# Causal self attentions of a fused perceiver: the mask product in bf16, and VectorE's order in the top-32 attention

## The chip, the cores and the metric

The kernel runs on one core of a Trainium2 chip, as one program that does four passes over the data. The metric is the device time in microseconds from start to end.

## What is computed

The reference is a small perceiver of four layers. Sixteen batches of 64 latent tokens with 128 features attend to a context of 1601 rows (cross attention), then to each other (self attention), then pass a feed-forward part; each part works on a layer norm of x and is added to x. Two of the self attentions are causal, with 16 heads of 8 features, and the change is in these:

```python
# a2: rotary, causal
att = jnp.einsum('bhqd,bhkd->bhqk', q, k) / scale
att = jnp.where(tril, att, -jnp.inf)
y = jnp.einsum('bhqk,bhkd->bhqd', jax.nn.softmax(att, axis=-1), v)

# a3: causal, softmax over the 32 largest scores of each row
scores = jnp.where(causal, -jnp.inf, jnp.einsum('bhqd,bhkd->bhqk', q, k) / math.sqrt(D_HEAD))
vals, idx = jax.lax.top_k(scores, 32)
masked = jnp.put_along_axis(jnp.full_like(scores, -jnp.inf), idx, vals, axis=-1, inplace=False)
out = jnp.einsum('bhqk,bhkd->bhqd', jax.nn.softmax(masked, axis=-1), v)
```

## The kernel before

One pass of the loop holds two pairs of batches: x is 128 rows (two batches of 64 tokens) by 2x128 columns. A pass runs fifteen stages one after another, each a block with a barrier of all engines at its start and end: cross0 twice, self attention a0 (not causal), experts, cross1 twice, a recurrence, experts, cross2, self attention a2 (causal), experts, cross3 twice, self attention a3 (`self_attention_top`), and a last quantised layer. Then the result is stored, the semaphores are cleared, and the next pass begins. Everything runs in f32 except parts of cross0.

Inside a block each engine has its own queue, in the order in which its function issues the instructions, and semaphores tie the queues together.

A stage begins with a layer norm (`LayerNorm`): VectorE takes statistics (L195 to L201), GpSimd the power (L211), VectorE scales each half of x (L204), TensorE turns both halves with two transposes (L218), and ScalarE copies them to `x_normed_T` (L225). TensorE's queue reaches the transposes only after what it was given ahead of them.

**`self_attention`** serves a0 (not causal) and a2 (causal). In a2 TensorE first puts the mask into the four banks of the scores: four products L866 of the identity `ident` (128x128) and the mask `causal`, repeated over 8 heads (512 columns), with `start=True, stop=False`. The mask is 0 or -1e30. Then come the transposes, the projections of q, k and their rotary partners (L873, eight records), the values (L879), and the scores (L889), which in a2 are added to the mask in the banks (`start=not causal`). VectorE forms q and k (L946 to L955), places the values (L967), waits for the scores and takes the row maxima and shifts in two halves (L977, L978). ScalarE takes the exponentials (L923); TensorE transposes them (L898), ScalarE moves them (L928), and TensorE weighs the values (L906).

**`self_attention_top`** is a3. Rows 32 to 63 of each batch ("high") may see more than 32 keys and need a choice of the 32 largest; rows 0 to 31 ("low") see at most 32 and need none. The mask is put into the banks by four quarters of 32 partitions, for each two high products of 512 columns (L1068) and two low ones of 256 columns (L1070). Then come the transposes, the projections (L1075), the values (L1081, L1084) and the scores L1097, first all high rows (`scored` 1), then all low rows (`scored` 2), 128 f32 products in all. An f32 product shows as two loads and two products in the trace.

ScalarE's queue: the copy of x_normed_T; the copy of the high scores (L1140, `copied`); after `shifted_low` the low exponentials (L1142, `expd_low`); 24 copies of the values (L1151, L1155); the exponentials of the first pair (L1160); the low probabilities (L1166); and the high ones (L1170).

VectorE's queue: q and k with bias (L1187), the queries (L1190), the output bias (L1193); it waits for `scored` 2, then takes maximum and shift of the low rows (L1196, L1197, `shifted_low`); it waits for `copied`, and then chooses. For each of the two pairs k it makes four turns of eight MAX8 (L1234) and eight MATCH_REPLACE8 (L1241), each turn taking out the eight largest. After the turn with number 2 of the first pair comes `divide_low` (sums L1211, reciprocals L1212, then L1204, which waits for TensorE's L1110), after the same turn of the second pair `divide_high(0)`. The sync queue loads the next pass's x and context at the start of a3's block (L2356 to L2369).

```python
            dve.wait_ge(scored.sem, scored.at(2))
            of = mxL.rearrange("p (g x) -> p g x", g=2)
            link(dve.tensor_reduce(of, psL, AX.X, ALU.max))
            dve.tensor_tensor(flat(eL), psL, of.unsqueeze(3).broadcast_to((P, 2, 8, HALF)),
                              ALU.subtract).then_inc(shifted_low.sem, 1)
...
            dve.wait_ge(copied.sem, copied.at(1))
```

Of the kernel before, what the change touches and what calls it, by code (L numbers as in the profile page):

```python
# [10 lines left out]
BF16 = mybir.dt.bfloat16  # L11
ACT = mybir.ActivationFunctionType
# [3 lines left out]
P = 128  # L16
# [806 lines left out]
assert SA_M + 4 * H <= EXPERTS0  # L823


def self_attention(nc, M, n, *, rope, biased, causal, scale, load=None):
# [9 lines left out]
    chain_c = M.count("sa_dve_chain")  # L836
    pre = n + "_"
# [18 lines left out]
    with nc.Block(no_gpsimd_drain=True) as block:  # L856
        if load is not None:
            @block.sync
            def _(sp):
                load(sp)  # L860

        @block.tensor
        def _(pe):
            if causal:
                for g in range(4):
                    pe.matmul(ps[:, 8 * g:8 * (g + 1), :], M.w("ident"),  # L866
                              M.w("causal").unsqueeze(1).broadcast_to((P, 8, T)), start=True, stop=False,
                              skip_group_check=True)
# [50 lines left out]
        def _(act):  # L919
            norm.on_scalar(act)  # L920
# [83 lines left out]
    expd.passed(2)  # L1004

# [11 lines left out]
assert TK_TOPS + 128 <= X_NEXT  # L1017


def self_attention_top(nc, M, n, *, scale, top, load):  # L1020
# [11 lines left out]
    chain_c = M.count("tk_dve_chain")  # L1032
    assert top == HALF
# [25 lines left out]
    with nc.Block(no_gpsimd_drain=True) as block:  # L1059
        @block.sync  # L1060
        def _(sp):
            load(sp)

        @block.tensor
        def _(pe):
            for b, hh, r in quarters:
                for g in range(2):
                    pe.matmul(psH[r, g], M.w("ident")[:, HALF:T], M.w("causal").unsqueeze(1).broadcast_to((P, 8, T)),  # L1068
                              start=True, stop=False, skip_group_check=True)
                    pe.matmul(psL[r, g], M.w("ident")[:, 0:HALF],  # L1070
                              M.w("causal")[:, 0:HALF].unsqueeze(1).broadcast_to((P, 8, HALF)),
                              start=True, stop=False, skip_group_check=True)
# [64 lines left out]
        def _(act):  # L1137
            norm.on_scalar(act)
# [42 lines left out]
        def _(dve):  # L1181
# [4 lines left out]
            for i, (dst, bias) in enumerate(((q, "bq"), (k_, "bk"))):  # L1186
# [7 lines left out]
            dve.wait_ge(scored.sem, scored.at(2))  # L1194
            of = mxL.rearrange("p (g x) -> p g x", g=2)
            link(dve.tensor_reduce(of, psL, AX.X, ALU.max))  # L1196
            dve.tensor_tensor(flat(eL), psL, of.unsqueeze(3).broadcast_to((P, 2, 8, HALF)),  # L1197
                              ALU.subtract).then_inc(shifted_low.sem, 1)
# [31 lines left out]
            for k in BOTH:  # L1230
                src = s
                for turn in range(top // 8):
# [11 lines left out]
                    if k == 0 and turn == 2:  # L1244
                        divide_low()
# [14 lines left out]
    for c in (formed, scored, shifted, expd):  # L1260
        c.passed(2)
# [1323 lines left out]
```

## Time and profile before

| | |
|---|---|
| median of 3 runs | 4670.45 us (4664.6 to 4676.9) |
| the profiled execution's own time | 4667.6 us |
| its span | 4666.2 us |
| mean granted TensorE clock | 0.894 |
| TensorE products, busy | 3586.1 us (77%) |
| VectorE, busy | 2757.8 us (59%) |
| ScalarE, busy | 2154.6 us (46%) |
| GpSimd, busy | 1093.2 us (23%) |

Busy times add the untouched stages to the touched ones, so they say little about a change in two short stages; the timeline of one pass does. In it, PE is TensorE's products, PEld its weight loads, DVE VectorE, ACT ScalarE, POOL GpSimd, PEq TensorE's sequencer. "issue" as the reason of an idle time means that the engine waited for nothing that the profile shows. [...] L12 is line 12 of the kernel before.

### The profile page before, as it was taken

The numbers are of one execution on the slowest core, as the hardware profiler recorded it, in microseconds if no ns is written. First come the engines' busy times: TensorE is split into PE (matmuls) and PEld (weight loads), VectorE is DVE, ScalarE is ACT, GpSimd is POOL, SyncE is SP. The second block draws the span as 40 slices with busy tenths as digits, with TensorE's granted clock in tenths as the row PEclk, the third lists the DMA queues.
The fourth block names the chain that finished last, engine by engine and source line by source line (L and its number), as shares of the span: only waits on it lengthen the run. The fifth ranks groups of instructions, "written<-read, shape, count | busy, mean of one in ns | idle before, by whom it ended". The sixth has DMA issues, their size and how long they took to land. (4 is left out here: it accounts for less than half of the span.)

```text
span 4666.2 us, 67864 instructions
## 1 busy us (share of the span) xinstructions
PE 3586.1 (77%) x25068; PEld 2540.1 (54%) x25068; DVE 2757.8 (59%) x6781; ACT 2154.6 (46%) x4170; POOL 1093.2 (23%) x705
## 2 busy tenths in 40 slices
PE   4776777899577678789857776789977767688996
PEld 3444545677345445577634544567754454366774
DVE  3885552466787654346678665435667855543665
ACT  2764442333485544233457454324436745432442
POOL 1544340000253433000035253200004524410000
PEclk9998998899698899789979898879988989897997
DMA  6540002010353001100145200200005510020001
GB/s 203 70 80 11 11 19 96 4 33 30 44 65 67 18 11 48 61 11 25 30 64 69 47 15 11 108 1 18 18 30 74 70 35 15 11 108 1 18 18 31
DMA packets 108133, 198.80 MB, mean 43 GB/s; under 512 B 9442, under 2 KB 84108, under 8 KB 105868
## 3 DMA queue, kind: packets, MB, share of 16 engines
q1 hardware_dynamic: 107788, 194.25, 18.6%
q8 instruction: 210, 3.44, 0.3%
q14 instruction: 135, 1.11, 0.1%
HBM read 141.23 MB, written 0.52 MB: 30 GB/s over the span
## 5 line engine op out<-in xcount | busy, mean ns | idle before, releaser
L211 POOL TENSOR_TENSOR stat<-stat,weights 128x2 f32<-128x2 f32 (+1 forms) x60 | 38.6, 643 | 2318.7 <-DVE stat L201 2186.9
L733 DVE TENSOR_SCALAR_CACHE_REDUCE arena<-scores_banks 128x1024 f32<-128x1024 f32 (+1 forms) x512 | 486.4, 987 | 40.5 <-PE scores_banks L544 39.8
L701 POOL TENSOR_TENSOR arena<-arena 128x1601 f32<-128x1601 f32 x120 | 431.8, 3598 | 322.1 <-DVE arena L746 322.1
L644 ACT ACTIVATE arena<-arena,small 128x1601 f32<-128x1601 f32 x256 | 418.9, 1636 | 135.7 <-DVE small L736 132.3
L1787 POOL TENSOR_TENSOR row_numbers<-row_numbers,weights 128x8 f32<-128x8 f32 (+1 forms) x224 | 368.1, 1645 | 387.1 <-DVE row_numbers L1832 384.5
L272 PE MATMUL scores_banks<-ctx_cols,arena 128*128 128x512 f32 (+3 forms) x1088 | 417.0, 535 | 37.7 <-PEq L2090 21.8
L298 PE MATMUL bank_d<-arena,ctx_rows 128*128 128x128 f32 (+3 forms) x3536 | 423.0, 277 | 4.3 <-DVE arena L2180 4.3
L298 PEld LDWEIGHTS bank_d<-arena,ctx_rows 128*128 128x128 f32 (+1 forms) x3536 | 405.3, 192 | 5.8 <-DVE arena L2180 5.8
L544 PE MATMUL scores_banks<-arena,weights 128*128 128x512 bf16 (+1 forms) x1024 | 262.6, 348 | 108.0 <-DVE arena L733 72.3
L272 PEld LDWEIGHTS scores_banks<-ctx_cols,arena 128*128 128x128 f32 (+1 forms) x1088 | 198.3, 194 | 255.9 <-issue 237.4
L1831 DVE TENSOR_REDUCE row_numbers<-weights 128x8 f32<-128x512 f32 (+1 forms) x224 | 152.7, 682 | 222.7 <-ACT weights L1714 209.6
L314 ACT ACTIVATE arena<-arena,small 128x1601 f32<-128x1601 f32 x136 | 222.5, 1636 | 111.6 <-DVE small L349 111.0
L343 DVE TENSOR_TENSOR arena<-scores_banks,arena 128x1601 f32<-128x1601 f32 x128 | 232.9, 1819 | 49.4 <-PE scores_banks L272 49.4
L1650 PE MATMUL bank_d<-arena,weights 128*128 128x128 f32 (+2 forms) x1792 | 228.1, 281 | 26.6 <-DVE small L1881 13.4
L1650 PEld LDWEIGHTS bank_d<-arena,weights 128*128 128x128 f32 (+2 forms) x1792 | 209.4, 191 | 65.8 <-DVE small L1881 39.9
L345 DVE CUSTOM_DVE_ANT_0 arena<-arena 128x1601 f32<-128x1601 f32 x128 | 234.0, 1828 | 4.4
L544 PEld LDWEIGHTS scores_banks<-arena,weights 128*128 128x128 bf16 x1024 | 68.0, 99 | 276.0 <-DVE arena L733 193.9
L225 ACT ACTIVATE x_normed_T<-bank_a 128x256 f32<-128x256 f32 (+1 forms) x52 | 18.2, 351 | 385.3 <-PE bank_a L218 385.3
L1734 ACT ACTIVATE arena<-arena,small 128x1665 f32<-128x1665 f32 x64 | 107.8, 1685 | 162.8 <-DVE small L1887 161.6
L1598 PE MATMUL scores_banks<-weights 128*128 128x512 f32 (+1 forms) x272 | 153.2, 647 | 30.5 <-DVE weights L1839 30.5
L324 ACT ACTIVATE arena<-bank_a 128x512 f32<-128x512 f32 (+1 forms) x188 | 95.7, 509 | 164.7 <-PE bank_a L283 164.7
L353 DVE RECIPROCAL small<-small 128x1 f32<-128x1 f32 x136 | 22.3, 164 | 248.2 <-ACT arena L314 248.2
(425 smaller groups left out, 7862.0 us busy)
## 6 DMA issues: line engine op xcount, KB each, us to landing
arena<-weights SPq DMA_DIRECT2D x256, 150.1 KB, 4.5
weights<-in_weights SPq DMA_DIRECT2D x8, 4096.0 KB, 12.9
ctx_cols<-in_ctxT SPq DMA_DIRECT2D x34, 800.5 KB, 7.4
ctx_rows<-in_ctx SPq DMA_DIRECT2D x34, 768.0 KB
arena<-weights SPq DMA_DIRECT2D x128, 100.1 KB, 4.6
arena<-in_experts SPq DMA_DIRECT2D x4, 3072.0 KB, 10.1
weights<-in_weights SPq DMA_DIRECT2D x1, 11791.0 KB, 43.0
arena<-in_ctxT SPq DMA_DIRECT2D x8, 800.5 KB
```

Of the source, the lines that this page charges most:

```text
L272: mm = pe.matmul(M.psS[r, a:a + m], queries, keys(b, a, m), start=True, stop=True)
L298: mm = pe.matmul(M.psD[:, r], values(b, j), pt[0:m, j * P + r.start:j * P + r.stop], start=(j == 0), stop=(j == len(tiles) - 1))
L314: act.activation(buf(u), buf(u), ACT.Exp, bias=col(0, u), scale=scale, accum_out=col(1, u)).then_inc(probs.sem, 1)
L343: dve.tensor_tensor(buf(u), ps, keep(u), ALU.mult).then_inc(used.sem, 1)
L345: link(dve.tensor_tensor_reduce(buf(u), buf(u), bias(u), 1.0, -3e38, ALU.add, ALU.max, col(2, u)))
L544: mm = pe.matmul(M.psS[:, a:e], unit_queries(u)[:, P * s:P * (s + 1)], stack(u)[:, a:e], start=True, stop=True)
L644: act.activation(buf(u, s), buf(u, s), ACT.Exp, bias=negmax_col(u, s), accum_out=first_total(u) if s == 0 else second_total(u)).then_inc(p ...
L701: pool.tensor_tensor(buf(u, 0), buf(u, 0), buf(u, 1), ALU.add).then_inc(weights.sem, 1)
L733: dve.tensor_scalar(buf(u, s)[:, a:e], M.psS[:, a:e], 1.0, None, ALU.mult, ALU.max, accum_out=max_col(u, s, p)).then_inc(used.sem, 1)
L1598: pe.matmul(key_bank(n)[0:m, :], lhs, M.w("x1_wk"), start=True, stop=True).then_inc(kproj.sem, 1)
L1650: mm = pe.matmul(M.psD[:, 0:P], rows[0:m, b, j, :], pt[0:m, j * P:(j + 1) * P], start=(j == 0), stop=(j == NK - 1))
L1787: pool.tensor_tensor(stat_cols(n, 1)[0:m], stat_cols(n, 0)[0:m], half[0:m, 0:8], ALU.pow).then_inc(rn.sem, 1)
```

## The change

The two causal stages put the mask into the banks with bf16 operands. At the start of the block ScalarE rounds `ident` and `causal` into the arena (`round_mask`, two activations of 128x128 and 128x64), and TensorE waits for both before its first mask product. The products keep their number, shape and order. In a3 VectorE's handling of the low rows becomes a function, `shift_low`, called after the first turn (turn 0) of the first pair instead of ahead of the choice, and `divide_low` moves from after turn 2 to after turn 3 of the first pair.

```diff
+def mask_operands(M, start):
+
+    return M.at(start, P // 2).bitcast(BF16), M.at(start + P // 2, T // 2).bitcast(BF16)
+
+
+def round_mask(act, M, start, done):
+    ones, mask = mask_operands(M, start)
+    act.activation(ones, M.w("ident"), ACT.Copy).then_inc(done.sem, 1)
+    act.activation(mask, M.w("causal"), ACT.Copy).then_inc(done.sem, 1)
...
             if causal:
+                ones, mask = mask_operands(M, SA_MASK)
+                pe.wait_ge(rounded.sem, rounded.at(2))
                 for g in range(4):
-                    pe.matmul(ps[:, 8 * g:8 * (g + 1), :], M.w("ident"),
-                              M.w("causal").unsqueeze(1).broadcast_to((P, 8, T)), start=True, stop=False,
-                              skip_group_check=True)
+                    pe.matmul(ps[:, 8 * g:8 * (g + 1), :], ones, mask.unsqueeze(1).broadcast_to((P, 8, T)), start=True,
+                              stop=False, skip_group_check=True)
...
         def _(act):
+            if causal:
+                round_mask(act, M, SA_MASK, rounded)
             norm.on_scalar(act)
...
+            pe.wait_ge(rounded.sem, rounded.at(2))
             for b, hh, r in quarters:
                 for g in range(2):
-                    pe.matmul(psH[r, g], M.w("ident")[:, HALF:T], M.w("causal").unsqueeze(1).broadcast_to((P, 8, T)),
-                              start=True, stop=False, skip_group_check=True)
-                    pe.matmul(psL[r, g], M.w("ident")[:, 0:HALF],
-                              M.w("causal")[:, 0:HALF].unsqueeze(1).broadcast_to((P, 8, HALF)),
+                    pe.matmul(psH[r, g], ones[:, HALF:T], mask.unsqueeze(1).broadcast_to((P, 8, T)), start=True, stop=False,
+                              skip_group_check=True)
+                    pe.matmul(psL[r, g], ones[:, 0:HALF], mask[:, 0:HALF].unsqueeze(1).broadcast_to((P, 8, HALF)),
                               start=True, stop=False, skip_group_check=True)
...
         def _(act):
+            round_mask(act, M, TK_MASK, rounded)
             norm.on_scalar(act)
...
-            dve.wait_ge(scored.sem, scored.at(2))
-            of = mxL.rearrange("p (g x) -> p g x", g=2)
-            link(dve.tensor_reduce(of, psL, AX.X, ALU.max))
-            dve.tensor_tensor(flat(eL), psL, of.unsqueeze(3).broadcast_to((P, 2, 8, HALF)),
-                              ALU.subtract).then_inc(shifted_low.sem, 1)
+
+            def shift_low():
+                dve.wait_ge(scored.sem, scored.at(2))
+                of = mxL.rearrange("p (g x) -> p g x", g=2)
+                link(dve.tensor_reduce(of, psL, AX.X, ALU.max))
+                dve.tensor_tensor(flat(eL), psL, of.unsqueeze(3).broadcast_to((P, 2, 8, HALF)),
+                                  ALU.subtract).then_inc(shifted_low.sem, 1)
...
                     src = w
-                    if k == 0 and turn == 2:
+                    if k == 0 and turn == 0:
+                        shift_low()
+                    if k == 0 and turn == 3:
                         divide_low()
```

## Rows read from the trace of the kernel before

**Rows 1.** Timeline, a2, first pass: start us, us, engine, line, operation; [idle before <-releaser]

```profile
805.04 6.35 PE L866 MATMUL scores_banks<-weights 128*128 128x512 f32 x8 [0.83 <-PEq L393]
...
806.82 0.60 DVE L204 TENSOR_SCALAR x_normed<-x_state,stat 128x128 f32<-128x128 f32 x2 [0.81 <-POOL stat L211]
...
811.23 0.38 PE L218 MATMUL bank_a<-weights,x_normed 128*128 128x128 f32 x2
...
814.12 0.69 DVE L946 TENSOR_TENSOR arena<-bank_a,weights 128x512 f32<-128x512 f32 x1 [6.05 <-PE bank_c L873]
...
816.96 1.23 DVE L955 TENSOR_TENSOR arena<-arena,weights 128x1024 f32<-128x1024 f32 x1
...
820.61 1.23 DVE L977 TENSOR_REDUCE arena<-scores_banks 128x16 f32<-128x1024 f32 x1 [0.81 <-PE scores_banks L889]
...
828.39 6.88 PE L906 MATMUL bank_d<-arena 128*128 128x32 f32 x32
```

**Rows 2.** Timeline, a0 (the same function without a mask), first pass

```profile
325.21 0.60 DVE L204 TENSOR_SCALAR x_normed<-x_state,stat 128x128 f32<-128x128 f32 x2 [0.82 <-POOL stat L211]
...
330.64 0.69 DVE L946 TENSOR_TENSOR arena<-bank_a,weights 128x512 f32<-128x512 f32 x1 [4.18 <-PE bank_c L873]
...
332.69 1.22 DVE L955 TENSOR_TENSOR arena<-arena,weights 128x1024 f32<-128x1024 f32 x1
...
335.60 1.22 DVE L977 TENSOR_REDUCE arena<-scores_banks 128x16 f32<-128x1024 f32 x1 [0.53 <-PE scores_banks L889]
...
343.11 4.02 PE L906 MATMUL bank_d<-arena 128*128 128x32 f32 x32
```

**Rows 3.** Windows: us, busy by engine (instructions), granted clock, DMA share, GB/s

```profile
326.00:328.00 2.00, 1.53 (x5) 1.05 (x5) 0.35 (x2) 0.38 (x1) 0.00 (x0) 0.50 1.08 467
...
808.00:810.00 2.00, 2.00 (x3) 0.75 (x3) 0.07 (x1) 0.00 (x0) 0.00 (x0) 0.50 0.00 0
...
812.00:814.00 2.00, 1.91 (x8) 1.44 (x8) 0.00 (x0) 0.04 (x1) 0.00 (x0) 1.00 0.00 0
...
851.00:877.00 26.00, 26.00 (x183) 24.38 (x181) 4.33 (x15) 11.73 (x28) 0.00 (x0) 0.99 0.01 1
```

**Rows 4.** Timeline, a3, first pass

```profile
1152.11 1.02 PE L1068 MATMUL scores_banks<-weights 128*32 128x512 f32 x2 [0.69 <-PEq L393]
...
1153.89 0.60 DVE L204 TENSOR_SCALAR x_normed<-x_state,stat 128x128 f32<-128x128 f32 x2 [0.82 <-POOL stat L211]
...
1158.74 0.44 PE L218 MATMUL bank_a<-weights,x_normed 128*128 128x128 f32 x2
...
1163.61 1.38 PE L1097 MATMUL scores_banks<-arena 32*32 32x64 f32 x116
1167.05 1.35 PE L1097 MATMUL scores_banks<-arena 32*32 32x64 f32 x128 [2.06 <-issue]
...
1167.45 1.02 ACT L1140 ACTIVATE arena<-scores_banks 128x1024 f32<-128x1024 f32 x1 [7.86 <-PE scores_banks L1097]
1171.05 0.35 PE L1097 MATMUL scores_banks<-arena 32*32 32x32 f32 x12 [2.65 <-issue]
...
1171.55 0.69 DVE L1196 TENSOR_REDUCE arena<-scores_banks 128x16 f32<-128x512 f32 x1 [8.26 <-PE scores_banks L1097]
...
1172.88 1.10 DVE L1234 MAX8 arena<-arena 128x8 f32<-128x64 f32 x8
...
1175.90 1.11 DVE L1234 MAX8 arena<-arena 128x8 f32<-128x64 f32 x8
...
1183.79 0.97 DVE L1204 TENSOR_TENSOR arena<-bank_d,arena 32x64 f32<-32x64 f32 x4 [0.88 <-PE bank_b L1110]
```

**Rows 5.** DMA queues, 1168.0 to 1169.5 us: packets, MB, share of 16 engines

```profile
q8 instruction: 1, 0.02, 3.9%
```

**Rows 6.** The page's group of L544, then the timeline, a3, ScalarE's L1160

```profile
L544 PE MATMUL scores_banks<-arena,weights 128*128 128x512 bf16 (+1 forms) x1024 | 262.6, 348 | 108.0 <-DVE arena L733 72.3
...
1178.85 2.02 ACT L1160 ACTIVATE arena<-arena 128x64 f32<-128x64 f32 x8
```

More of the change, by code:

```diff
@@ L822 @@
 SA_M = SA_ATT + 4 * P
-assert SA_M + 4 * H <= EXPERTS0
+SA_MASK = SA_M + 4 * H
+assert SA_MASK + 96 <= EXPERTS0
+def mask_operands(M, start):
[4 more added lines that the diff above has]
+    act.activation(mask, M.w("causal"), ACT.Copy).then_inc(done.sem, 1)
 def self_attention(nc, M, n, *, rope, biased, causal, scale, load=None):
@@ L836, in self_attention @@
     chain_c = M.count("sa_dve_chain")
+    rounded = M.count("sa_mask_rounded")
     pre = n + "_"
@@ L1004, in self_attention @@
     expd.passed(2)
+    if causal:
+        rounded.passed(2)
 def load_away(sp, M, k, weights):
@@ L1016 @@
 HALF = T // 2
-assert TK_TOPS + 128 <= X_NEXT
+TK_MASK = TK_TOPS + 128
+assert TK_MASK + 96 <= X_NEXT
 def self_attention_top(nc, M, n, *, scale, top, load):
@@ L1032, in self_attention_top @@
     chain_c = M.count("tk_dve_chain")
+    rounded = M.count("sa_mask_rounded")
+    ones, mask = mask_operands(M, TK_MASK)
     assert top == HALF
@@ L1259, in self_attention_top @@
         c.passed(1)
-    for c in (formed, scored, shifted, expd):
+    for c in (formed, scored, shifted, expd, rounded):
         c.passed(2)
```

## The prediction

> **What bounds the kernel now.** The page comes first: TensorE is busy for over three quarters of the span, but that is a mean over fifteen stages, most of them untouched. The program makes four passes; I read the timeline of the first over the two touched stages, and the other three repeat it.
>
> In a2 (the causal `self_attention`) the path is latency, not load: normalise, turn, project, score, soften, sum. x is normalised by L204 from 806.82, but TensorE turns it only at 811.23, because it is still in the mask product L866, which ran from 805.04 for 6.35 us [rows 1]. The same function without a mask (a0) shows the path with nothing ahead of it: from L204 to L946 it takes 325.21 to 330.64, 5.43 us, against 806.82 to 814.12, 7.30 us in a2 [rows 1, 2].
>
> The clock in these stretches matters. While the mask product ran, the granted clock was 0.50 (1.2 GHz); after it had kept TensorE busy it was 1.00 (2.4 GHz) for the projections of a2, while a0, with nothing ahead of them, has them at 0.50 [rows 3].
>
> In a3 (`self_attention_top`) the mask products start at 1152.11 and TensorE turns at 1158.74, though L204 starts at 1153.89. Then come projections, values and the scores L1097 from 1163.61. Two things are to be seen there [rows 4]. The scores are not bound by their own work: 116 pairs of load and product take 1.38 us, then TensorE stands 2.06 us for "issue", 128 pairs take 1.35 us, then 2.65 us again, then 12 pairs. And VectorE, busy without a break from 1171.55 on but for 0.88 us ahead of the first L1204, begins only once the last low product is there, though ScalarE had copied the high rows (L1140, 1167.45 plus 1.02) by 1168.47. From 1171.55 VectorE is the bound of the stage.
>
> **The gaps in L1097.** Between the two gaps lie exactly 128 products and 128 loads, 256 instructions, and in the second gap the instruction queue moves one packet of 0.02 MB, and nothing else moves [rows 5]. I read them as waits for the next block of 256 instructions, so a gap is tied to a place in the code. L1097 has 256 products (116, 128 and 12), the first half for the high rows; all four passes are split so. The high rows need 128 pairs, and the first gap comes after pair 116, ahead of their end.
>
> **Part 1, the mask in bf16.** *ScalarE* gets two casts per stage at its very start, where it stands idle. Neither is in the trace. The nearest row is 8 activations of 128x64 in 2.02 us, 0.25 us each [rows 6]; the 128x1024 copy L1140 at 1.02 us is the other end. I take 0.5 us for both, the product beginning 0.6 us after the block does; the ends are 0.4 and 1.5 us. They hold up nothing else: x_normed_T's copy, queued behind them, comes over a microsecond later.
>
> *a2.* Four f32 products become four bf16 ones. A bf16 product of 512 columns took 0.256 us on average (262.6 us over 1024) [rows 6]; at the low clock I take 0.43, between 0.256 and 0.51 (twice it). Four are 1.7 us: begun at 805.6, over at 807.3, when x is just normalised. So the path becomes that of a0, at the low clock: 5.43 plus 0.1 us instead of 7.30, gain 1.8. Turning alone is 3.9 us sooner (811.23 to 807.3), but 2.1 of them go to projections at 1.2 instead of 2.4 GHz. In a0 the clock then rises in time for the scores: from L955 to L977 a0 takes 2.91 us (332.69 to 335.60), a2 3.65 (816.96 to 820.61) [rows 1, 2]. I take those 0.7 us as well: 2.5 us for a2. Unpriced in the sum is L906: 4.02 us in the first pass of a0, 6.88 in a2 [rows 1, 2]. Which it is hangs on where the clock's changes fall: two of the four passes of a0 had the short one, none of a2. The ends for a2: 0.8 us (scores stay slow, casts a microsecond later) and 5.4 (L906 short).
>
> *a3.* Sixteen f32 products (8 of 512 columns, 8 of 256) become bf16. They take 6.63 us now at the full clock. A quarter is 1.66 us, if neighbouring quarters go on running beside each other; twelve products' worth of 0.256 us in series is 3.1 us. I take 1.7: it keeps the overlap that the f32 ones show. Begun at 1152.7, over at 1154.4; x is normalised at 1154.5 (1153.89 and 0.60). Turning moves from 1158.74 to 1154.45, gain 4.3 us (ends 1.9, in series and with late casts, and 4.4).
>
> **Part 2, what falls out of the instruction count.** An f32 product is two loads and two products, a bf16 one a load and a product (1024 of each for L544). a2 loses 8 instructions, a3 32; the new waits ride on a load. So blocks end 40 instructions, 20 pairs, later in L1097: after pairs 136 and 264. The high rows, 128 pairs, are then ahead of the first gap, and the second falls behind the 256th pair, where TensorE waits for the low exponentials anyway. ScalarE's copy comes a gap sooner: 2.06 us (0 if the blocks do not move).
>
> **Part 3, the order of VectorE.** It no longer waits for the low scores but begins MAX8 when the high ones are copied: 1171.55 becomes 1168.51, gain 3.0 us. The low rows' 1.33 us (1171.55 to 1172.88) are not saved, they come after turn 0. Is their cover complete? With L1097 from 1159.3, high rows end at 1160.85, the copy is done at 1162.1, MAX8 and replacing take 3.02 us (1172.88 to 1175.90), so `shift_low` asks for the low scores at 1165.1. These need the second block: asked for about when L1097 begins and there 3.4 to 4.0 us later as now (1163.61 to 1167.05, 1167.05 to 1171.05), then 120 pairs, some 1.4 us: 1164.1 to 1164.7. Just in time; a block late by more than half a microsecond shows in full. Behind `shift_low` stand the low exponentials, then on ScalarE the values, the exponentials of the first pair and TensorE's L1104 and L1110. All move 3.0 us later against VectorE's start, and `divide_low` is moved by one turn of some 3.0 us as well, so its wait of 0.88 us stays within 0.3. SP's loads for the next pair start at the block's begin as before; no queue is passed.
>
> **Sum.** a3: 4.3 + 2.06 + 3.0 = 9.4 us (1171.55 to 1162.15). a2: 2.5. Together 11.9 us a pass, 47.6 us in four. The profiled execution took 4667.6 us (span 4666.2): 4620. The median of the runs is 2.9 us above it; I leave the forecast on the profiled one.
>
> **A rule against the change.** In a2 the lighter product leaves TensorE at 0.50 for the projections, as a0's rows show: 2.1 us of the 3.9 are given back, and that is in the sum. [...]
>
> **Rivals.**
> *The gaps stay in place* (15%). If they come from something other than instruction blocks, say from the loads that keep the DMA queues full until then, L1097 keeps a gap ahead of its high rows: a3 gains 7.3, the whole 4 x 9.8 = 39 us, 4628. For it: the first gap is not the same in each pass (1.80 to 2.35 us over the four), as if other traffic had a say. Against: exactly 256 instructions lie between the gaps. [...]
> *The clock helps* (10%). L906 of a2 gets the high clock: 2.9 us more a pass, up to 4608.
> *The clock falls in a3* (8%). TensorE has 5 us less to do there; were all from L218 to L1097 (1158.74 to 1163.61, 4.9 us) to take twice as long at 1.2 GHz, a3 would gain 4.5 and the whole be 4640. Against: TensorE works without a long pause ahead of it.
> *The bf16 product is no shorter* (5%): casts 0.6 us late in both stages, only the order pays: 4 x (3.0 - 1.2) = 7 us, 4660, no change.
> *Slower* (2%). The expert stage after a2 does its products at 0.99 for 26 us [rows 3]. Should the thinner a2 keep the clock at 0.50 through them, that costs up to 26 us a pass; from 15.5 us on ((47.6 + 14) / 4) the kernel is slower, at full price 4724. Against: that stage loads TensorE fully itself.
>
> **How the numbers follow.** The forecast has 60%, 4620. The range 4604 to 4640 takes in the gaps, the helping clock and the falling one, the late casts and the product in series (1.4 us a pass); it leaves out the last two rivals and the tails. About 0.3%, 14 us, can be told from no change. Faster 93%, same 5%, slower 2%.
>
> **What would show it.** In a2: L866 at about 1.7 us from 0.6 us after the block's start, turning 0.4 us after L204 begins, L873 of a2 at 0.50, L977 some 2.5 us sooner. In a3: turning 4.3 us sooner, about 136 pairs of L1097 ahead of one gap and 120 behind it, L1140 some 1.8 us after L1097 begins, MAX8 right behind it, L1196 after the first turn without a wait, and one wait of about 0.9 us in L1204. The forecast fails if the pairs split otherwise, if L1196 waits over 1 us, or if stages with no edit move by more than 2 us a pass.

## The result and the profile after

| | before | after |
|---|---|---|
| median | 4670.36 us (4664.6 to 4676.9, 4 runs) | 4641.82 us (4639.61 to 4649.3, 4 runs) |
| ratio | | 0.9941 [0.9924, 0.9959] |
| profiled execution, its own time | 4667.6 us | 4649.3 us |
| its span | 4666.2 us | 4647.9 us |
| mean granted clock | 0.894 | 0.887 |

The change gains 28.5 us, 0.6%, where 47.6 were forecast: 4641.8 us against a forecast of 4620 and an upper end of 4640. The profiled execution of the changed kernel is the slowest of its four; what is read from it below is inside stages. Lines have moved: L1068, L1070, L1075, L1097, L1140, L1196, L1204 and L1234 of before are now L1090, L1092, L1096, L1118, L1162, L1220, L1228 and L1258; in `self_attention` L866, L873, L946, L955 and L977 are now L881, L887, L962, L971 and L993. In the experiments with added lines the same statements of a3 stand five to eight lines further on (L1220 as L1225 or L1226, L1228 as L1233 or L1234).

First a3. The timeline of the changed kernel, first pass, in the form of [rows 4]:

```profile
1149.61 0.31 ACT L834 ACTIVATE arena<-weights 128x128 bf16<-128x128 f32 x1 [7.36 <-PEq L393]
...
1149.82 0.24 ACT L835 ACTIVATE arena<-weights 128x64 bf16<-128x64 f32 x1
...
1150.11 0.43 PE L1090 MATMUL scores_banks<-arena 128*32 128x512 bf16 x4 [1.18 <-ACT arena L835]
...
1150.66 0.32 PE L1092 MATMUL scores_banks<-arena 128*32 128x256 bf16 x4
...
1151.42 0.60 DVE L204 TENSOR_SCALAR x_normed<-x_state,stat 128x128 f32<-128x128 f32 x2 [0.82 <-POOL stat L211]
...
1151.82 0.59 PE L218 MATMUL bank_a<-weights,x_normed 128*128 128x128 f32 x2 [0.84 <-DVE x_normed L204]
...
1152.88 2.08 PE L1096 MATMUL bank_a<-x_normed_T,weights 128*128 128x256 f32 x4 [0.47 <-ACT x_normed_T L225]
...
1159.73 2.08 PE L1118 MATMUL scores_banks<-arena 32*32 32x64 f32 x136
1161.81 1.02 ACT L1162 ACTIVATE arena<-scores_banks 128x1024 f32<-128x1024 f32 x1 [8.98 <-PE scores_banks L1118]
1162.94 1.11 DVE L1258 MAX8 arena<-arena 128x8 f32<-128x64 f32 x8 [5.48 <-ACT arena L1162]
...
1164.36 1.47 PE L1118 MATMUL scores_banks<-arena 32*32 32x32 f32 x120 [2.54 <-issue]
...
1165.98 0.69 DVE L1220 TENSOR_REDUCE arena<-scores_banks 128x16 f32<-128x512 f32 x1
...
1178.23 0.97 DVE L1228 TENSOR_TENSOR arena<-bank_d,arena 32x64 f32<-32x64 f32 x4 [1.10 <-PE bank_b L1131]
```

To be seen: the sixteen mask products begin 0.5 us after the block and are over by 1150.98, in 0.87 us for 6.63. TensorE then stands for 0.84 us until x is normalised. The order of the rest is the forecast one: 136 pairs of scores, one gap, 120 pairs; MAX8 right behind ScalarE's copy; the low rows' reduction L1220 without a wait. But the projections L1096 take 2.08 us, and everything up to the scores is slow. The same projections in the timeline of the kernel before:

```profile
1159.65 1.13 PE L1075 MATMUL bank_a<-x_normed_T,weights 128*128 128x256 f32 x4 [0.47 <-ACT x_normed_T L225]
```

and its window there:

```profile
1159.00:1161.00 2.00, 1.53 (x14) 0.83 (x12) 0.18 (x1) 0.38 (x1) 0.00 (x0) 1.00 1.13 375
```

The windows of this stretch in the changed kernel say why (columns as in [rows 3]: us, busy by engine, granted clock, DMA share, GB/s):

```profile
1150.00:1152.00 2.00, 1.04 (x17) 0.54 (x17) 1.11 (x6) 0.06 (x1) 0.70 (x1) 1.00 0.33 78
1152.00:1154.00 2.00, 1.53 (x5) 1.08 (x5) 0.94 (x2) 0.38 (x1) 0.00 (x0) 0.61 0.88 314
1154.00:1156.00 2.00, 2.00 (x15) 0.73 (x13) 0.97 (x3) 0.00 (x0) 0.00 (x0) 0.50 1.03 325
```

The granted clock falls from 1.00 to 0.50 in the second of them. Worked out from the records of all four passes, it falls 2.7 to 2.9 us after the stage's first statistics (L195), and stays there for the rest of the stage in three of them; in the third it comes back 6.8 us later, until 16.4. Before, it fell only 16.7 us after L195, with the scores of the high rows done. The next pair's loads don't explain the slow projections, as they fill the DMA queues in both kernels (DMA share 1.03 after, 1.13 before). Measured from L195, first pass:

```
us after L195                  before  forecast  after   clock kept (below)
turning L218 begins              6.6      2.4      2.2     2.3
scores begin                    11.5      7.2     10.1     7.2
first VectorE work behind them  19.45    10.05    13.31    9.85
low rows' reduction waits         -       0        0       1.37
L1204 (L1228) waits              0.88     0.9      1.10    1.32
stage                           58.55    49.15    52.63   50.71
```

The rows close: 58.55 less the 6.14 us by which VectorE begins sooner, plus 0.22 of longer wait, is 52.63. Over the four passes the stage takes 52.67 us on average, before 58.09: 5.4 us gained, 9.4 forecast.

Now a2, timeline, first pass, beside [rows 1, 2]:

```profile
806.18 1.89 PE L881 MATMUL scores_banks<-arena 128*128 128x512 bf16 x4 [1.31 <-ACT arena L835]
...
807.48 0.60 DVE L204 TENSOR_SCALAR x_normed<-x_state,stat 128x128 f32<-128x128 f32 x2 [0.81 <-POOL stat L211]
807.88 0.73 PE L218 MATMUL bank_a<-weights,x_normed 128*128 128x128 f32 x2
...
812.90 0.69 DVE L962 TENSOR_TENSOR arena<-bank_a,weights 128x512 f32<-128x512 f32 x1 [4.17 <-PE bank_c L887]
...
815.74 1.23 DVE L971 TENSOR_TENSOR arena<-arena,weights 128x1024 f32<-128x1024 f32 x1
...
819.03 1.23 DVE L993 TENSOR_REDUCE arena<-scores_banks 128x16 f32<-128x1024 f32 x1 [0.45 <-PE scores_banks L903]
...
826.81 6.88 PE L920 MATMUL bank_d<-arena 128*128 128x32 f32 x32
```

From L204 to the first use of the projections it is 5.42 us (807.48 to 812.90; forecast 5.5, before 7.30), and from L204 to the row maxima 11.55 (before 13.79). The stage goes from 34.65 to 32.41 us, 2.24 gained where 2.5 were forecast. Over the four passes the gain is 1.98 us on average, as the third pass of the kernel before took only 33.66.

### The profile page after: what moved, and what is told of

Its sections match the earlier page's. It is cut to its first block and busy times, and to the rows that moved or that the text cites. A ratio compares the mean times of both kernels' runs of the same rounds, so it can differ in the third digit from the quotient of the medians.

```text
span 4647.9 us, 67632 instructions
## 1 busy us (share of the span) xinstructions
PE 3561.6 (77%) x24900; PEld 2541.3 (55%) x24988; DVE 2758.8 (59%) x6781; ACT 2160.2 (46%) x4186; POOL 1093.8 (24%) x705
## 3 DMA queue, kind: packets, MB, share of 16 engines
q8 instruction: 210, 3.44, 0.3%
## 5 line engine op out<-in xcount | busy, mean ns | idle before, releaser
L544 PE MATMUL scores_banks<-arena,weights 128*128 128x512 bf16 (+1 forms) x936 | 244.6, 347 | 124.1 <-DVE arena L733 79.8
L544 PEld LDWEIGHTS scores_banks<-arena,weights 128*128 128x128 bf16 x1024 | 68.9, 100 | 276.8 <-DVE arena L733 193.6
L324 ACT ACTIVATE arena<-bank_b 128x512 f32<-128x512 f32 (+1 forms) x180 | 93.4, 519 | 157.9 <-PE bank_b L283 157.9
## 6 DMA issues: line engine op xcount, KB each, us to landing
arena<-in_experts SPq DMA_DIRECT2D x4, 3072.0 KB, 10.1
```

What stands on the lines that cost most here:

```text
L324: act.activation(pt[0:m, js[0] * P:(js[-1] + 1) * P], banks[g % 3][0:m, 0:len(js) * P], ACT.Copy).then_inc(moved.sem, 1)
L544: mm = pe.matmul(M.psS[:, a:e], unit_queries(u)[:, P * s:P * (s + 1)], stack(u)[:, a:e], start=True, stop=True)
```

## The experiments

Each kernel below is one edit away from another one; times are medians, with before's on the same chip in brackets. The stage times are from the one profiled execution of each, a3 as a mean of its four passes. Before itself has medians from 4669.0 to 4676.5 us in the five groups of runs, each on a chip of its own, so wholes of different groups compare by their ratio, and to some microseconds only.

```
kernel                     whole us            ratio [95%]               a3 us
before                     4670.4                                        58.09
changed                    4641.8 (4670.4)     0.9941 [0.9924, 0.9959]   52.67
changed, a second time     4642.6 (4675.6)     0.9927 [0.9915, 0.9940]   52.79
order only                 4653.3 (4676.5)     0.9951 [0.9939, 0.9963]   55.65
mask only                  4650.8 (4676.5)     0.9947 [0.9934, 0.9960]   55.33
mask in a2 only            4658.8 (4676.5)     0.9962 [0.9949, 0.9974]   58.22
clock kept                 4629.4 (4676.5)     0.9904 [0.9889, 0.9920]   50.47
clock kept, front only     4623.8 (4671.2)     one run                   50.44
clock kept, behind only    4620.8 (4671.2)     one run                   50.46
blocks back                4651.2 (4675.6)     0.9944 [0.9932, 0.9957]   52.79
late loads                 4633.1 (4669.0)     0.9928 [0.9908, 0.9948]   49.45
first pair first           4626.3 (4675.6)     0.9892 [0.9878, 0.9906]   48.90
late low rows              4620.8 (4675.6)     0.9883 [0.9868, 0.9897]   48.11
late low rows, no filler   4634.4 (4671.2)     0.9917 [0.9900, 0.9933]   51.57
```

### The change taken apart

*Order only*: the kernel before with nothing but `shift_low` and the two moved calls (the last two hunks of the diff).

> The kernel before with VectorE's new order alone (shift_low after turn 0, divide_low after turn 3), masks in f32. Theory A (the change's gain in a3 was cut because the clock fell to 1.2 GHz ahead of the projections): here TensorE's work is that of before, so the clock stays at 1.00 to the scores, L1097 splits 116/128/12, MAX8 starts right after the copy of the high rows, and a3 takes 3.0 us less a pass (58.1 to 55.1 us on average): 12 us less in all, 4658. Theory B (the order itself gains little, because the wait moves to the low chain and comes back in L1204): a3 gains under 1.5 us, 4665 or more, and L1204 waits over 2 us.

a3 gained 2.44 us on average. The clock stayed at 1.00 until 16.5 to 16.8 us after L195 and the pairs split 116, 128 and 12. In the first pass VectorE began at 16.19 instead of 19.45, and the stage fell by 3.05.

*Mask only*: the changed kernel with VectorE's order of before.

```diff
-            def shift_low():
-                dve.wait_ge(scored.sem, scored.at(2))
...
+            dve.wait_ge(scored.sem, scored.at(2))
...
-                    if k == 0 and turn == 0:
-                        shift_low()
-                    if k == 0 and turn == 3:
+                    if k == 0 and turn == 2:
                         divide_low()
```

> Masks in bf16 in both stages, VectorE's old order. Theory A: the clock falls as in the changed kernel, L1097's twin splits 136/120, VectorE starts when the low scores end, about 16.3 us after L195 instead of 19.5: a3 gains 3.1 us, a2 with the stage behind it 2.8, 5.9 us a pass, 24 us in all, 4647. Theory B (order gains little): nearly all of the change's 28.5 us is here, 4643. Were the clock to stay at 1.00, a3 would gain 6 us and the whole be 4635.

The pairs split 136 and 120, the clock fell 2.8 to 3.1 us after L195 in every pass, and a3 gained 2.76 us where the forecast's terms for mask and blocks had 6.4. Order and mask together are 5.2, the changed kernel has 5.4: inside a3 the parts add up, and of the 4.0 us that are missing there 3.6 belong to the mask and the blocks, 0.6 to the order, within 0.2.

*Mask in a2 only*: `round_mask` and the bf16 operands taken out of a3 again, and the order of before.

> bf16 mask in a2 alone, a3 as before. Both theories: a2 32.4 us (before 34.7), the expert stage behind it 0.6 us less, a3 unchanged at about 58 with the clock at 1.00 until its scores: 2.8 us a pass, 11 us in all, 4659. If stages without an edit move with the clock's phase, the sum misses this by up to 5 us and the stage table shows in which stages.

a2 took 32.34 to 32.62 us, a3 stayed where it was (58.22) with the clock at 1.00, and its pairs split 120, 128 and 8: eight instructions fewer ahead of it, four pairs. Its profiled execution, 4674.5 us, is the slowest of its five and shows a second effect, in stages that no edit touches (further down).

The wholes do not add up as a3 does. The order alone is 23.2 us under before, of which a3 has 9.8; the mask alone 25.7; the mask in a2 alone 17.7, where 11 were expected and a2 with the experts behind it gained 10.4. Order and mask are 48.9 together, the changed kernel 28.5 and, the second time, 33. What is over lies in stages without an edit, or between executions; so the parts are read from the stages and not from the wholes.

### The clock in a3

*Clock kept*: the changed kernel, with three products in a3 whose result nobody reads (`bank_d` is written again later).

```diff
+            pe.matmul(M.psD[:, :], M.w("ident"), M.w("causal").unsqueeze(1).broadcast_to((P, 8, T)), start=True,
+                      stop=True, skip_group_check=True)
             pe.wait_ge(rounded.sem, rounded.at(2))
             for b, hh, r in quarters:
...
+            for _ in range(2):
+                pe.matmul(M.psD[:, :], ones, mask.unsqueeze(1).broadcast_to((P, 8, T)), start=True, stop=True,
+                          skip_group_check=True)
             norm.on_tensor(pe)
```

> The changed kernel with three idle products added to a3: one f32 product (4 instructions) into bank_d ahead of the wait for the rounded mask, and two bf16 products of 512 columns behind the mask; bank_d is overwritten later, the output is the same. Theory A: TensorE is busy through the stage's head, the clock stays at 1.00, projections take 1.1 us instead of 2.1 and the scores start some 2.9 us sooner, the pairs split 132/124; a3 gains 3.3 to 3.9 us over the changed kernel, 13 to 16 us in all, about 4628. Rival C (the projections are slow because the next pair's loads run beside them, or the casts hold TensorE): no gain, 4642 or above, L1096's twin still 2.1 us.

Its timeline, first pass, and its windows:

```profile
1148.60 1.10 PE L1087 MATMUL bank_d<-weights 128*128 128x512 f32 x2 [0.69 <-PEq L393]
...
1150.43 0.61 PE L1097 MATMUL bank_d<-arena 128*128 128x512 bf16 x2
...
1151.85 1.13 PE L1101 MATMUL bank_a<-x_normed_T,weights 128*128 128x256 f32 x4 [0.47 <-ACT x_normed_T L225]
...
1155.81 1.47 PE L1123 MATMUL scores_banks<-arena 32*32 32x64 f32 x132
1157.32 1.02 ACT L1167 ACTIVATE arena<-scores_banks 128x1024 f32<-128x1024 f32 x1 [5.53 <-PE scores_banks L1123]
1158.45 1.11 DVE L1263 MAX8 arena<-arena 128x8 f32<-128x64 f32 x8 [2.96 <-ACT arena L1167]
...
1161.31 1.41 PE L1123 MATMUL scores_banks<-arena 32*32 32x32 f32 x124 [4.02 <-issue]
...
1162.82 0.69 DVE L1225 TENSOR_REDUCE arena<-scores_banks 128x16 f32<-128x512 f32 x1 [1.37 <-PE scores_banks L1123]
```

```profile
1152.00:1154.00 2.00, 2.00 (x26) 1.05 (x26) 1.01 (x4) 0.00 (x0) 0.00 (x0) 1.00 0.99 372
...
1158.00:1160.00 2.00, 0.00 (x0) 0.00 (x0) 1.48 (x11) 0.35 (x1) 0.00 (x0) 1.00 1.07 304
```

The granted clock stays at 1.00 until 13.0 to 13.4 us after L195, L1101 takes 1.13 us again with the DMA queues as full as ever (share 0.99), and the scores begin at 7.2 us, the forecast's own figure. a3 falls by 2.2 us a pass to 50.47, where 3.3 to 3.9 were expected. So the low clock is shown as the cause of the late scores, and of 2.2 of the 4.0 us that are missing in a3. The rest has another place: a new wait, 1.37 us in the first pass and 0.75 to 1.32 in the others, stands in the low rows' reduction, behind a gap of 4.02 us (3.5 to 4.0 over the passes). The whole falls to 4629.4 us, 47.0 us under before on the same chip. That this is the size forecast for the change itself is luck: a3 gives 30.5 us of it, and some 5 us come from L920 in a2, which ran short in two passes and which this edit doesn't touch.

*Front only* and *behind only* keep one of the two fillers each.

> The changed kernel with the f32 idle product ahead of the mask alone. TensorE then stands idle some 0.5 us ahead of turning x instead of 0.84. If the front product is what keeps the clock, the scores start 7.2 us after L195 and split 134/122; if the pause behind the mask decides, the clock falls and they start at 10.1.

> The changed kernel with the two bf16 idle products behind the mask alone; the pause of 1.1 us ahead of the mask stays. If the front pause decides, the clock falls and the scores start 10.1 us after L195; if either product is enough, at 7.2. Split 134/122.

Either was enough: in both the scores begin at 7.2 us in all four passes, and a3 takes what it takes with both. *Behind only* leaves the pause of 1.18 us ahead of the mask as it is, so that pause by itself doesn't lose the clock. *Front only* lets TensorE begin after 0.70 us, and as the mask products then end later, the pause behind them shrinks from 0.84 to 0.30 us, as in *behind only*. No run has the pause of 0.84 us by itself, so whether that pause decides, or all the work ahead of turning together, stays open.

*The changed kernel a second time*, on the chip of the next group:

> The changed kernel itself, beside the three below on the same chip: 0.994 of the kernel before, the clock at 0.50 from some 3 us into a3 on, the scores starting 10.1 us after L195.

The clock fell 2.8 to 2.9 us after L195 in each pass and the scores began at 10.1. The fall is the kernel's, not one run's.

### Where the blocks of instructions end

*Blocks back*: in the kernel that keeps the clock, one of the two bf16 fillers is replaced by 13 tiny products.

```diff
-            for _ in range(2):
+            for _ in range(1):
                 pe.matmul(M.psD[:, :], ones, mask.unsqueeze(1).broadcast_to((P, 8, T)), start=True, stop=True,
                           skip_group_check=True)
+            for _ in range(13):
+                pe.matmul(M.psD[0:HALF, 0:HALF], ones[:, 0:HALF], mask[:, 0:HALF], start=True, stop=True,
+                          skip_group_check=True)
             norm.on_tensor(pe)
```

> e4_keep_clock with one of its two bf16 idle products replaced by 13 products of 32x32 (26 instructions in place of 2). If the gap in the scores is the wait for the next 256 instructions, the split moves back by 12 pairs, from 132 to 120, ahead of the high rows' end: MAX8 starts some 3.7 to 4.2 us later (13.7 us after L195 instead of 9.85), the low rows wait no more (1.4 us back), and a3 takes 2.5 us more a pass, 10 us in all over e4_keep_clock. If the gap comes with the DMA traffic or with time, the split shifts by under 3 pairs or follows the clock time, and the time stays that of e4_keep_clock.

Timeline, TensorE alone, first pass:

```profile
1157.11 1.41 PE L1126 MATMUL scores_banks<-arena 32*32 32x64 f32 x120
1161.32 1.35 PE L1126 MATMUL scores_banks<-arena 32*32 32x64 f32 x128 [2.80 <-issue]
1164.77 0.33 PE L1126 MATMUL scores_banks<-arena 32*32 32x32 f32 x8 [2.10 <-issue]
```

24 instructions more, and the gap moves from pair 132 to pair 120, in all four passes, ahead of the high rows' end: a3 takes 52.79 us, 2.3 more; the scores themselves begin 0.2 us later, at 7.44. The place of the gap is tied to the instruction count. The whole grew by 21.7 us, where 10 were expected; a3 explains 9.3, the rest lies in stages without an edit, or between the chips, and was not taken apart.

*Late loads*: in the kernel that keeps the clock, SP waits ahead of the loads for the next pair.

```diff
         def _(sp):
+            sp.wait_ge(scored.sem, scored.at(2))
             load(sp)
```

> The kernel that keeps the clock, with one edit: in the last attention the sync queue's loads of the next pair (x, context columns and rows) wait for the low scores, so that no transfer runs while TensorE fetches instructions. In the kernel that keeps the clock those loads hold the DMA queues at a share of about 1.0 until some 12 us into the stage, the gap in the scores product is 3.7 to 4.2 us, and the low rows' reduction waits 1.37 us. Theory A (the fetch of the block stands behind those loads): the block then comes 3.4 to 3.9 us after the previous block's end, as in the kernel before, where the queues were empty by then; the gap after pair 132 falls from 3.7-4.2 to 2.0-2.5 us, the reduction of the low rows waits for nothing, the stage takes 49.0 to 49.4 us instead of 50.5, MAX8 stays at 9.85 us after the first statistics; the whole some 5 us shorter, 4624. Theory B (the fetch takes that long by itself after so many small products): gap and waits as before, stage 50.2 to 50.7, the whole unchanged at 4629 within 3. Against both: if the loads, begun 7 us later, reach into the next stages and hold up what uses the context, the last layer or the first cross attention gets longer.

Timeline and one window, first pass:

```profile
1156.63 1.48 PE L1124 MATMUL scores_banks<-arena 32*32 32x64 f32 x132
1158.56 1.24 PE L1124 MATMUL scores_banks<-arena 32*32 32x32 f32 x124 [0.45 <-issue]
...
1162.31 0.69 DVE L1226 TENSOR_REDUCE arena<-scores_banks 128x16 f32<-128x512 f32 x1
```

```profile
1156.00:1158.00 2.00, 2.00 (x144) 1.61 (x145) 0.32 (x1) 0.00 (x0) 0.00 (x0) 1.00 0.03 8
```

The gap of 4.02 us is 0.45 us (0.63 to 0.76 in the other passes), less than the 2.0 to 2.5 that theory A had, and the low rows wait for nothing. The instruction queue's packets (16 KB each, from the DMA records, first pass) show where the time was:

```
us after L195         loads of the next pair   packets of TensorE's instructions begin at
before                  1.1 to 12.6              12.4, 16.6
changed                 1.1 to 12.8              12.1, 16.4
clock kept              1.1 to 13.7              10.2, 13.9
late loads             11.6 to 23.8               6.8, 10.3
```

With the queues empty the packet comes 3.4 us sooner (2.9 to 3.2 in the other passes) in the same program but for SyncE's wait. In all four kernels, in every pass, the pairs go on 1.2 to 1.5 us after a packet has ended, so this packet is what the gap waits for. a3 takes 49.44 or 49.45 us in all four passes, 1.0 less on average and 1.27 less in the first, where 1.37 us of wait are gone. The whole did not follow: 4633.1 where 4624 were expected, with the first cross0 of passes 2 to 4 at 126.2 us where the kernel that keeps the clock had 122.5 to 124.7. Whether the later loads do that stays open: the changed kernel's second trial has 126.4 to 126.5 there with the loads where they were.

### What is late next

*First pair first*: in the kernel that keeps the clock, ScalarE takes the first pair's exponentials ahead of the low rows' instead of behind the copies of the values (they need only the first turn, `shifted`).

```diff
+            exponentials(0)
             act.wait_ge(shifted_low.sem, shifted_low.at(1))
             act.activation(eL, eL, ACT.Exp, scale=scale).then_inc(expd_low.sem, 1)
             act.wait_ge(vals.sem, vals.at(1))
...
-            exponentials(0)
```

> e4_keep_clock with ScalarE's exponentials of the first pair ahead of the low rows' exponentials, where ScalarE waits anyway. Theory: L1233's wait of 1.3 us for the low products is the low rows' chain on ScalarE, 2.0 us of which are these exponentials; it falls to 0 and a3 gains 1.1 to 1.3 us a pass, 5 us in all over e4_keep_clock. Rival: the chain is bound by TensorE (block of instructions, low clock), and the wait stays.

```profile
1176.21 0.97 DVE L1233 TENSOR_TENSOR arena<-bank_d,arena 32x64 f32<-32x64 f32 x4
```

L1233 waits for nothing in any pass, where it waited 1.28 to 1.40 us. a3 takes 48.90 us, 1.57 less: 1.35 on average from this wait, and 0.28 from the low rows' reduction, which still waits for 0.72 to 1.08 us.

*Late low rows*: on top of it, shifting and dividing of the low rows come one turn later each.

```diff
-                    if k == 0 and turn == 0:
+                    if k == 0 and turn == 1:
                         shift_low()
-                    if k == 0 and turn == 3:
+                    if k == 1 and turn == 0:
                         divide_low()
```

> e6_pair_first with shift_low after turn 1 and divide_low after turn 0 of the second pair. The low scores are then there (the wait of 1.4 us ahead of the maximum goes), and the later low chain is covered by the second pair's first turn: a3 gains 1.4 us a pass over e6_pair_first, 2.5 over e4_keep_clock, 10 us in all. Rival: TensorE's high products of the first pair, which stand behind the low division, now start too late, and the wait comes back at divide_high.

VectorE's timeline, first pass, around the two moved calls:

```profile
1160.94 1.11 DVE L1263 MAX8 arena<-arena 128x8 f32<-128x64 f32 x8 [2.96 <-ACT arena L1167]
...
1166.80 0.69 DVE L1225 TENSOR_REDUCE arena<-scores_banks 128x16 f32<-128x512 f32 x1
...
1178.99 0.97 DVE L1233 TENSOR_TENSOR arena<-bank_d,arena 32x64 f32<-32x64 f32 x4
```

From MAX8 at 1160.94 on VectorE has no wait in either place. a3 is 48.11 or 48.12 us in all four passes, 10.0 less than before and 0.8 less than with the first pair first (1.4 expected), and 4620.8 us is the best time that several runs support. The gap in the scores is still 3.5 to 4.0 us there; nothing waits for it.

*Late low rows, no filler*: the same order without the three idle products.

> The changed kernel with the order of e7_late_low (first pair's exponentials first, low rows after turn 1, low division in the second pair), without idle products. The clock falls as in the changed kernel, the scores start at 10.1 us and MAX8 at 13.3; only the wait of 1.1 us in the low division goes: a3 about 51.6 instead of 52.7, 4 us less in all than the changed kernel. If e7_late_low's gain over e4_keep_clock (2.4 us a pass) does not need the clock, a3 is 50.3.

51.57 us in a3, as expected, and 4634.4 in all: the order alone is worth 1.1 us a pass on the changed kernel, and the idle products 3.5 more. Here nothing else waits, so this is the clean price of the low clock: MAX8 begins at 13.31 us after L195 without the fillers and at 9.86 with them, and 3.5 us a pass is all of the difference between the stages.

## Why the prediction was wrong, step by step

**The step that failed** is in Part 1, a3: the clock was taken as staying at 1.00 once the mask product was shortened. It fell to 0.50 at 2.7 to 2.9 us after L195, and the scores began at 10.1 us (9.9 in the third pass) instead of 7.2. The text had the case as the rival *The clock falls in a3* and gave it 8%, because "TensorE works without a long pause ahead of it". That reason was read from the kernel before. In the changed one TensorE stands 1.18 us ahead of the mask (0.69 before), works 0.87 us, and stands 0.84 us more. The rival's mechanism was right and so was its bound: it gave a3 4.5 us instead of 9.4; measured are 5.4, and 7.6 once the clock is kept. In a2 the same loss was priced and met to within 0.3 us in the first pass, because a0 showed it as a row; for a3, which has no twin without a mask, no row was looked for that has so little work ahead of the projections at the full clock. The kernel that keeps the clock has three products more in a3 and takes less time there, 50.47 us for 52.67. The traces give the clock as a share of full speed alone; no run shows the GHz that the prediction and the expectation of *order only* put beside it. What the sum needs is the ratio, and that is shown: the projections take 2.08 us at 0.50 (L1096) and 1.13 at 1.00 (L1075).

**The mask product in a3** was mis-sized the other way, 0.87 us for the 1.7 taken. The shorter product gained nothing, since x is not normalised sooner, and it may have had a part in the step that failed: begun at 1150.11, a product of 1.7 us would have run to 1151.81, when TensorE turns x, and left no pause. *Behind only*, whose work ahead of L218 ends 0.3 us before it, kept the clock; a mask product of 1.7 us was not run.

**The split of the scores** at pair 136 came as worked out, in each pass: 40 instructions fewer, 20 pairs, so the new waits added none. Each later kernel moved it by half its change in instructions (120, 132, 134).

**Cover of the low rows.** The text said "just in time; a block late by more than half a microsecond shows in full". In the changed kernel the slow clock made room, and L1220 waits for nothing in the first pass and for 0.21 to 0.56 us in the others. With the clock kept the low rows come 1.37 us too late in the first pass, and L1233 waits 1.32 us: the 9.6 us by which MAX8 is sooner (19.45 to 9.85) become 7.8 (58.55 to 50.71). The step behind it, that the next block is there 3.4 to 4.0 us after L1097 begins, was taken from gaps whose second had idle DMA queues; with the loads of the next pair running it is 5.5 us (1155.81 to 1161.31). Even without the fall of the clock a3 would have gained 7.6 us, not 9.4.

**VectorE's order** gave 2.44 us on average where 3.0 stood. The 3.0 were the first pass's, and that one measured 3.05; in the others the low scores had come sooner (MAX8 at 19.98 or 19.99 us after L195 in two passes, 20.54 in one, 20.78 in the first).

**a2** gave 2.24 for 2.5 in the first pass, 1.98 on average: turning and projections as priced, the scores 0.36 us sooner instead of 0.7. **The experts behind a2** gained 0.6 us a pass, which was not in the sum.

**The end of the stage.** The text has VectorE busy without a break but for the 0.88 us. It also waits for 2.00 us ahead of the second pair's L1204 and for 2.27 us ahead of L1255, at the stage's end. Both waits are the same in the changed kernel (2.00 and 2.26), so nothing in the sum hung on them.

**Stages without an edit.** Of the 47.6 us, a3 gave 21.7 for 37.6 and a2 7.9 for 10.0; with 2.5 from the experts behind a2 that is 32.1 us over the four passes of the profiled execution. Taken from 4667.6 it would be 4635.5, inside the range that had the falling clock in it. The other twelve stages give 13.7 back, and the range had nothing for them. Nearly half of that is one place, the two cross3 stages of the third pass, and the stretch at the low clock has doubled there. Stage times of before and after, with the us at clock 0.50 behind the stroke:

```
                        cross0 first     cross3 first    cross3 second
before, third pass      122.22 / 11.5    136.89 /  6.8   135.69 /  6.8
changed, second pass    126.28 / 22.8    136.65 /  6.8   135.64 /  6.8
changed, third pass     126.37 / 23.0    139.91 / 13.7   138.89 / 13.7
```

The forecast named a move of over 2 us in a stage without an edit as one of the things that would make it fail. It did: cross3 by 3.0 and 3.2 us in one pass, the first cross0 by up to 4.2. It isn't steady: the profiled execution of the changed kernel's second trial has no slow cross3 but three slow cross0; the one with the mask in a2 only has the slow cross3 in the first pass. What decides in which pass the clock falls there stays open; some 10 us over four passes is also what the runs of either kernel spread by (12.3 and 9.7 us).

The other rivals: *the gaps stay in place* fell for the place, but its reason for doubt was sound: in the first pass the gap was 4.02 us with the next pair's loads running and 0.45 with them late. *The clock helps* (the short L906) did not come in the changed kernel; it is there in single passes of other kernels (L920 3.87 or 3.88 us instead of 6.88, a2 29.66 or 29.67 us in two passes of the one that keeps the clock). The 15.5 us named under *Slower* should be 15.4. *The bf16 product is no shorter* fell with 0.87 us for 6.63, and *Slower* with the experts behind a2, which got shorter.

## What to carry to other kernels

When work that an engine does while it would otherwise wait is made shorter, ask at which clock the work behind it will run: here 5.8 us less of mask product cost TensorE the full clock from the projections to the high rows' scores (2.9 us later than with it), and an idle product or two of 0.6 to 1.1 us in the same place gave it back. A wait that is "just in time" needs the durations from a stretch with the same other traffic; a gap measured with idle DMA queues (2.12 to 2.65 us here) was no price for one with full ones (3.5 to 4.0). And in a kernel of many stages, judge a small change by the stage's time in each pass, since stages that nobody touched moved by 3.0 to 4.2 us here, with twice the time at 0.50 in them (13.7 us for 6.8, 23.0 for 11.5).

## What the runs showed of the hardware

- The instruction queue (q8) moved 210 packets of 16 KB (3.44 MB) in the kernel before, whose TensorE has 50136 records of loads and products, and 256 such records lie between its two gaps; so a packet is read here as 256 of TensorE's instructions. In the kernel that keeps the clock, with the next pair's loads running (share 1.07 in the window from 1158), the gap at a block's end was 3.5 to 4.0 us and the packet began at 10.2 us after L195 in the first pass; with the loads out of the way (share 0.03) the gap was 0.45 us in the first pass and 0.63 to 0.76 in the others, and the packet began at 6.8. Empty queues alone don't close the gap: the second one of the kernel before, with nothing else moving, was 2.12 to 2.65 us. A likely reason, not tested, is that a block of 128 pairs of load and product took only 1.35 us, less than the 3.4 to 4.3 us between the starts of two packets.
- Sixteen bf16 mask products (form 128*32) took 0.87 us, an eighth of the f32 ones' 6.63, though the trace has half as many product records for them (16 for 32). The quarters overlap more in bf16: by the records of the first pass four products of 512 columns start within 0.05 us of each other and last 0.39 us each, while in f32 at most two start that close together, with the next two 0.43 us behind them.
- The loss of the clock was nearly all or nothing in a3: in the two kernels with one filler the scores began at 7.21 or 7.22 us after L195 in every pass; in the four kernels with the bf16 mask in a3 and no filler they began at 10.1 in 14 of 16 passes, and at 9.87 and 8.64 in the two in which the low clock ended sooner.
